# Every second tile fetches its sixteenth block of table rows by single-row copies, issued by SyncE and ScalarE

### What is the reference?

```python
x = x + gnn0(layernorm(x), adj, ...)      # attention over the 2048 nodes, masked by adj
x = x + lns_ffn(layernorm(x), ...)
x = x + gnn1(layernorm(x), adj, ...)      # the second attention, masked by adj
x = x + _L1_ffn_ref(layernorm(x), ...)

def _L1_ffn_ref(x, Wq_pk, pk_keys, Wq, keys_table, values_table, Wo):
    # HEADS = 8, NUM_KEYS = 128, PK_TOPK = FINAL_TOPK = 16, DIM = 128
    q = (x @ Wq).reshape(b, n, HEADS, DIM) * DIM ** (-0.5)
    kv_scores, indices = _pk(x, Wq_pk, pk_keys)       # softmax of the 16 best, their row numbers
    ind = indices + offsets[None, None, :, None]      # offset of the head: h * 16384
    k = einsum('bnhk,bnhkd->bnhd', kv_scores, keys_table[ind])
    v = einsum('bnhk,bnhkd->bnhd', kv_scores, values_table[ind])
    sim = where(causal, einsum('bihd,bjhd->bhij', q, k), neg)
    out = einsum('bhij,bjhd->bhid', softmax(sim), v)
    return out.transpose(0, 2, 1, 3).reshape(b, n, HEADS * DIM) @ Wo
```

### Which lines change?

The tiles whose sixteenth block is copied row by row are now t = 0, 2, 4, ..., 14 of each head (in the first head only 6 to 14). SyncE copies rows 0 to 79 of the block (registers loaded in lots of 32, 32 and 16); ScalarE copies the other 48, 24 in one step and 24 in the next, each 24 as 12 behind the softmax's exponential and 12 at the end of the step, after exp_best. The offsets have three buffers, each with its own semaphore. exp_best moves from the start of a step to the end of the step before. At the end of the second attention the first step of the fourth layer (projection of tile 5, keys and scores of tile 0) is put ahead of the last two groups of normalized rows, and VectorE spreads the weights of tile 1 ahead of the last ELU.

```diff
--- before.py
+++ after.py
@@ -44,11 +44,23 @@
 AHEAD = 4
 ROWS = 2 * RING
 ROW_BYTES = 2 * D * 4
-LOADED = 32
+LOADS = ((0, 32), (32, 64), (64, 80))
+ACT_FROM = 80
+ACT_LOADED = 24
+BY_ROWS = (0, 2, 4, 6, 8, 10, 12, 14)
+
+
+def turned_at(t, first, last):
+    a = t + AHEAD - 1
+    return by_rows(a % T, first and a < T) and not (last and a >= T)
 
 
 def by_rows(t, first):
-    return t % RING == RING - 1 and not (first and t == RING - 1)
+    return t in BY_ROWS and not (first and t <= AHEAD)
+
+
+def buffer_of(t):
+    return BY_ROWS.index(t) % 3
 
 
 
@@ -175,7 +187,7 @@
         pick = sb("pick", [P, TOPK, NCAND])
         rowf = sb("rowf", [P, TOPK])
         rowl = sb("rowl", [P, TOPK])
-        offs = sb("offs", [1, P], I32)
+        offs = sb("offs", [1, 3, P], I32)
         rows = sb("rows", [P, ROWS, TOPK], U32)
         nbest = sb("nbest", [P, 2])
         wexp = sb("wexp", [P, 2, TOPK])
@@ -223,8 +235,9 @@
         qp_full, qp_sb, sim_full, sim_sb, sim_free = sem("qp_full"), sem("qp_sb"), sem("sim_full"), sem("sim_sb"), sem("sim_free")
         best_ready, wexp_ready, rows_full = sem("best_ready"), sem("wexp_ready"), sem("rows_full")
         gathered = [[sem(f"gathered{i}_{q}") for q in range(QUARTERS)] for i in range(RING)]
-        slot_free = sem("slot_free")
-        rowl_full, offs_full, offs_sb, rows_in_sem = sem("rowl_full"), sem("offs_full"), sem("offs_sb"), sem("rows_in_sem")
+        slot_free, last_in = sem("slot_free"), sem("last_in")
+        rowl_full, offs_full, offs_sb = sem("rowl_full"), sem("offs_full"), sem("offs_sb")
+        copied_in = [sem(f"copied_in{i}") for i in range(3)]
         diag_ready, sum_full = sem("diag_ready"), sem("sum_full")
         kv_full, kt_full, kt_sb = sem("kv_full"), sem("kt_full"), sem("kt_sb")
         s_full, nmax_full, prob_full = sem("s_full"), sem("nmax_full"), sem("prob_full")
@@ -260,25 +273,25 @@
             sp.dma_start(wo[:, :], wo_d[0]).then_inc(wo_in, 16)
             table_bytes = table_d.rearrange("r d -> (r d)").bitcast(U8).rearrange("(o n) -> o n", o=1)
 
-            def fetch_rows():
+            def fetch_rows(t):
 
                 sp.wait_ge(offs_sb, 1)
                 sp.sem_inc(offs_sb, -1)
-                for c in range(0, P, LOADED):
+                for lo, hi in LOADS:
                     _, at = nc.values_load_multi_w_load_instructions(
-                        offs[0:1, c:c + LOADED], engines=(mybir.EngineType.SP,), min_val=0, max_val=(HEADS * NKV - 1) * ROW_BYTES,
+                        offs[0:1, buffer_of(t), lo:hi], engines=(mybir.EngineType.SP,), min_val=0, max_val=(HEADS * NKV - 1) * ROW_BYTES,
                         skip_runtime_bounds_check_because="row numbers are sums of a head's offset and two positions")
-                    for i in range(LOADED):
-                        sp.dma_start(ring[c + i:c + i + 1, RING - 1, TOPK - 1, :].bitcast(U8),
-                                     table_bytes[:, bass.ds(at[i], ROW_BYTES)]).then_inc(rows_in_sem, 16)
+                    for i in range(lo, hi):
+                        sp.dma_start(ring[i:i + 1, t % RING, TOPK - 1, :].bitcast(U8),
+                                     table_bytes[:, bass.ds(at[i - lo], ROW_BYTES)]).then_inc(copied_in[buffer_of(t)], 16)
 
             for t in range(T):
                 if by_rows(t, True):
-                    fetch_rows()
+                    fetch_rows(t)
             with sp.Fori(1, HEADS):
                 for t in range(T):
                     if by_rows(t, False):
-                        fetch_rows()
+                        fetch_rows(t)
             sp.wait_ge(out_ready, 1)
             o = out_d.rearrange("(t p) d -> p t d", p=P)
             sp.dma_start(o[:, 0:T - 3, :], xs[:, 0:T - 3, :]).then_inc(out_done, 16)
@@ -321,7 +334,7 @@
                     nc.gpsimd.indirect_dma_start(
                         ring[:, t % RING, k, :], None, table_d,
                         bass.IndirectOffsetOnAxis(ap=rows[:, t % ROWS, k:k + 1], axis=0),
-                    ).then_inc(gathered[t % RING][k // QK], 16)
+                    ).then_inc(last_in if t == T - 1 and k == TOPK - 1 else gathered[t % RING][k // QK], 16)
 
             for t in range(T):
                 gather(t, True)
@@ -833,10 +846,9 @@
 
             def step(t, first, last):
                 a = (t + AHEAD) % T
-                begun = not (first and t == 0)
-                find = begun and not (last and t >= T - AHEAD)
+                find = not (last and t >= T - AHEAD)
                 out = not (first and t < 2)
-                weigh = begun and not (last and t >= T - AHEAD + 1)
+                weigh = not (last and t >= T - AHEAD + 1)
                 if t == T - AHEAD and find:
                     v.tensor_scalar(hoff[:, :], hoff[:, :], float(NKV), None, ALU.add)
                 if find:
@@ -851,8 +863,7 @@
                 v.drain()
                 if find:
                     find_second(a)
-                if begun:
-                    score_max((t - 1) % T)
+                score_max((t - 1) % T)
                 if not (last and t == T - 1):
                     spread((t + 1) % T)
                 v.drain()
@@ -924,14 +935,15 @@
             find_all(4, True)
             normal(3)
             elu_in(4)
-            elu_out(4)
-            normal(4)
 
             dve.wait_ge(p_used, ROW_SLOTS[1] - 1)
             dve.sem_inc(p_used, -(ROW_SLOTS[1] - 1))
+            spread(1)
+            elu_out(4)
             weigh(AHEAD - 1)
+            normal(4)
             v.drain()
-            for t in range(T):
+            for t in range(1, T):
                 step(t, True, False)
             with dve.Fori(1, HEADS - 1):
                 for t in range(T):
@@ -1223,12 +1235,9 @@
             attend(1)
             query_out()
             sim_out(AHEAD)
+            elu_exp(3)
+            exp_best(AHEAD - 1)
             kv_out(0)
-            for g in (3, 4):
-                elu_exp(g)
-                norm_root(*GROUPS[g])
-                rows_in(g)
-                group_out(g)
 
 
             def project_out(t):
@@ -1267,11 +1276,35 @@
                 act.sem_inc(kt_full, -1)
                 s.activation(kT[:, t * P:(t + 1) * P], ps[:, 2, 0:P], ACT.Copy).then_inc(kt_sb, 1)
 
-            def offsets_out():
+            def offsets_out(t):
 
                 act.wait_ge(offs_full, 1)
                 act.sem_inc(offs_full, -1)
-                s.activation(offs[:, :], ps[0:1, 2, 0:P], ACT.Copy, scale=float(ROW_BYTES)).then_inc(offs_sb, 1)
+                s.activation(offs[:, buffer_of(t), :], ps[0:1, 2, 0:P], ACT.Copy, scale=float(ROW_BYTES)).then_inc(offs_sb, 1)
+
+            table_bytes = table_d.rearrange("r d -> (r d)").bitcast(U8).rearrange("(o n) -> o n", o=1)
+
+            def row_numbers(t, lo):
+
+                s.drain()
+                _, at = nc.values_load_multi_w_load_instructions(
+                    offs[0:1, buffer_of(t), lo:lo + ACT_LOADED], engines=(mybir.EngineType.Activation,), min_val=0,
+                    max_val=(HEADS * NKV - 1) * ROW_BYTES,
+                    skip_runtime_bounds_check_because="row numbers are sums of a head's offset and two positions")
+                return at
+
+            def fetch_rows(t, lo, at):
+                for i, row in enumerate(at):
+                    act.dma_start(ring[lo + i:lo + i + 1, t % RING, TOPK - 1, :].bitcast(U8),
+                                  table_bytes[:, bass.ds(row, ROW_BYTES)]).then_inc(copied_in[buffer_of(t)], 16)
+
+            def fetched(t, first, last):
+
+                for part in range(2):
+                    a = t + AHEAD - 1 - part
+                    if by_rows(a % T, first and a < T) and not (last and a >= T):
+                        return a % T, ACT_FROM + part * ACT_LOADED
+                return None
 
             def load_head(h):
                 act.dma_start(wpkq[:, :], wpkq_d[h]).then_inc(head_in, 16)
@@ -1279,23 +1312,23 @@
                 act.dma_start(keyd[DK:2 * DK, NKEY:2 * NKEY], pkk_d[h, DK:2 * DK, :]).then_inc(head_in, 16)
 
             def step(h, t, first, last):
-                if not (last and t >= T - AHEAD + 1):
-                    exp_best((t + AHEAD - 1) % T)
                 if not (last and t >= T - AHEAD - 1):
                     project_out((t + AHEAD + 1) % T)
                 if t + AHEAD + 1 == T - 1 and not last:
 
                     load_head(h + 1)
-                if t % RING == 0 and not (first and t == 0):
-                    offsets_out()
+                if turned_at(t, first, last):
+                    offsets_out((t + AHEAD - 1) % T)
                 if last and t == T - 1:
                     softmax(t - 1)
                     turned_out(t - 1, PARITY[t - 1], t)
                     return
-                if first and t == 0:
-                    key_out(0)
-                    return
                 softmax((t - 1) % T)
+                fetch = fetched(t, first, last)
```

(52 more changed lines are left out.)

### What did one profiled run look like?

The page is one execution under the profiler, slowest core; times in us unless marked ns, Lnnn a source line. Parts: engine busy times, 40 slices in busy tenths (PEclk is TensorE's granted clock), DMA queues, the critical chain, the costliest instruction groups (busy, mean ns, idle before and its releaser), DMA issues. The chain is left out here.

```text
span 2835.4 us, 47902 instructions
## 1 busy us (share of the span) xinstructions
PE 2204.5 (78%) x11489; PEld 1779.6 (63%) x11489; DVE 1866.2 (66%) x6336; ACT 784.0 (28%) x2063; POOL 1933.4 (68%) x2033
## 2 busy tenths in 40 slices
PE   6948678887788777887788777877778777877787
PEld 6948556766566655666566655665566656665665
DVE  6689777766666666657666666656666666666641
ACT  5746422221122212221222122221223112221222
POOL 0003767777777777777777777777777777777774
PEclk8969889999999899998999899999999889988999
DMA  4301333333333333333333333333333333333332
GB/s 155 107 1 31 91 95 108 111 108 108 108 111 108 110 108 110 108 109 108 108 110 108 110 107 111 108 108 109 107 110 109 108 108 110 108 109 107 107 108 78
DMA packets 116173, 293.47 MB, mean 104 GB/s; under 512 B 37600, under 2 KB 49248, under 8 KB 113792
## 3 DMA queue, kind: packets, MB, share of 16 engines
q0 software_dynamic: 96816, 264.50, 32.2%
q1 hardware_dynamic: 14880, 23.22, 2.5%
q10 hardware_dynamic: 4144, 2.17, 0.3%
HBM read 288.69 MB, written 1.05 MB: 102 GB/s over the span
## 5 line engine op out<-in xcount | busy, mean ns | idle before, releaser
L321 POOL DMA_INDIRECT ring<-table,rows x2017 | 1925.8, 955 | 707.7 <-issue 578.3
L1565 PE MATMUL ps<-ring,staged 128*128 128x256 f32 x4096 | 1002.6, 402 | 180.8 <-DMA ring<-table,rows 159.3
L1565 PEld LDWEIGHTS ps<-ring,staged 128*128 128x128 f32 x4096 | 811.1, 201 | 347.1 <-DMA ring<-table,rows 201.4
L807 DVE RECIPROCAL prec<-psum_row 128x1 f32<-128x1 f32 x128 | 20.9, 164 | 502.7 <-DVEq L806 502.4
L1641 PE MATMUL ps<-s2w,work 128*128 128x128 f32 x2176 | 306.3, 288 | 33.9 <-PEq L1639 33.2
L1177 ACT ACTIVATE work<-ps 128x256 f32<-128x256 f32 x128 | 49.2, 384 | 973.5 <-ACTq L1175 973.5
L1641 PEld LDWEIGHTS ps<-s2w,work 128*128 128x128 f32 x2176 | 274.1, 198 | 64.2 <-issue 60.6
L799 DVE TENSOR_REDUCE nmax<-ps 128x1 f32<-128x128 f32 (+7 forms) x127 | 162.6, 1281 | 206.0 <-DVEq L798 204.8
L1610 PE MATMUL ps<-work,qT 128*128 128x512 f32 (+3 forms) x576 | 242.9, 552 | 70.5 <-PEq L1602 67.7
L792 DVE TENSOR_TENSOR staged<-ps,wgt 128x2048 f32<-128x2048 f32 x128 | 291.8, 2280 | 0.2 <-issue 0.2
L1628 PE MATMUL ps<-ident,work 128*128 128x128 f32 x1088 | 188.8, 297 | 42.5 <-PEq L1551 22.2
(11 more groups left out here) (246 smaller groups left out, 2585.5 us busy)
## 6 DMA issues: line engine op xcount, KB each, us to landing
ring<-table SPq DMA_DIRECT2D x3968, 1.0 KB
ring<-table,rows POOLq DMA_INDIRECT x2017, 2.7
staged<-adj_in SPq DMA_DIRECT2D x16, 1024.0 KB, 4.9
xs<-x_in SPq DMA_DIRECT2D x4, 256.0 KB, 6.6
wpkq<-w_pkq ACTq DMA_DIRECT2D x7, 128.0 KB
out<-xs SPq DMA_DIRECT2D x1, 832.0 KB, 5.0
keyd<-pk_keys ACTq DMA_DIRECT2D x14, 32.0 KB
wo<-w_o ACTq DMA_DIRECT2D x7, 64.0 KB, 2.0
```

The source lines that it names most:

```text
L321: nc.gpsimd.indirect_dma_start(ring[:, t % RING, k, :], None, table_d, bass.IndirectOffsetOnAxis(ap=rows[:, t % ROWS, k:k + 1], axis=0),). ...
L1565: ins = m.matmul(to, diag(t)[:, k, :], ring[:, t % RING, k, :], start=(k == 0), stop=(k == TOPK - 1))
```

### How fast was the old version?

| what | value |
|---|---|
| median of 3 runs | 2839.55 us (2838.01 to 2840.1) |
| profiled execution: time, span | 2837.44 us, 2835.4 us |
| TensorE matmul (PE) busy | 2204.5 us, 78% |
| VectorE (DVE) busy | 1866.2 us, 66% |
| GpSimd (POOL) busy | 1933.4 us, 68%, of it 1925.8 us in 2017 indirect DMAs |
| ScalarE (ACT) busy | 784.0 us, 28% |
| mean granted TensorE clock | 0.928 of full speed |

### What was predicted before the run?

GpSimd's gathers were taken to bound the fourth layer: 2839.5 - 37.5 (gathers) - 3 (start hole) + 6 (short pieces that don't fit) = 2805 us, 8 in 10 between 2795 and 2832, with 0.09 for slower.

### Did it help?

Run time went up by 1.6%.

| | before | changed |
|---|---|---|
| median | 2839.05 us (2836.79 to 2840.85) | 2884.43 us (2875.48 to 2890.68) |
| ratio to before, 95% interval | | 1.0161 [1.0148, 1.0173] |
| profiled execution, span | 2835.4 us | 2882.7 us |
| indirect DMAs of GpSimd | 2017 | 1987 |
| copies of one row: SyncE, ScalarE | 3968, 0 | 4880, 2928 |

The account below looks back on a forecast made before the run.

Parts of the forecast that it names:

- The bound: Fourth layer: GpSimd's back-to-back gathers, one every 1.25 us, set the end; TensorE follows and waits for landed rows.
- the gain: GpSimd's stream in the fourth layer: 30 of 2017 gathers go, 30 x 1.25 = 37.5 us off.
- a pause of GpSimd of 8.0 us: Hole at 380 us: the re-ordered end of the second attention may shorten it, counted as 3 us.
- The price of a copy: Issue time: a copy takes SyncE 0.31 us, and ScalarE was assumed to issue alike.
- that of a piece: ScalarE's issue time in a step: 5.4 us for its first piece, 3.8 us for its second.
- Its strongest way to the slow side: ScalarE copies at 0.5 us: second pieces over 3 us late, 3020 us at worst or about 2860 us if mostly hidden.
- The end piece: ScalarE's second piece, 3.8 us against 2.8 us idle before L1238: projection and TensorE about 1.2 us later each step.
- The first piece: ScalarE before L1177: 12 x 0.31 + 24 x 0.07 = 5.4 us against a mean of 7.9 us idle.
- The slack: TensorE's wait for rows, 1.8 us a tile less 0.3 us of shrinking period: 1.5 us, so the delay just fits.

### Why the kernel got slower instead of 34 us faster

**The main cause.** For every second tile, ScalarE's 48 copies of one row and 48 register loads stand in the same stream as the PSUM copies that TensorE waits for, and cost TensorE 2.0 us a step, more than the 1.2 us a step that it had to spare behind GpSimd's gathers. With them left out and everything else kept the kernel took 2790.45 us, against 2884.43 us with them and about 2839 us before the change.

**The bound was read rightly, and so was the gain.** The forecast said that GpSimd's gathers, one every 1.25 us without a pause, set the pace, so that 30 fewer are worth 37.5 us, and it counted 3 us for a pause of GpSimd of 8.0 us near the start of the fourth layer. The re-ordered end of the second attention alone, on the kernel before, took 8.2 us off (ratio 0.9971 [0.9959, 0.9982]). Gathers and start together are 37.5 + 8.2 = 45.7 us, and the changed kernel without ScalarE's copies and loads was 47.6 us faster than before.

**The price of a copy was about right, that of a piece a little low.** In a step ScalarE issues a first piece behind the softmax (a drain, 24 register loads and 12 copies) and an end piece (12 copies). The forecast took SyncE's 0.31 us for ScalarE too; ScalarE takes 0.33 to 0.35 us (12 in 3.92 us, 12 in 4.17 us). Drain and 24 loads take 1.8 us, 12 copies 4.2 us: 6.0 us, where it had 5.4 us. Its strongest way to the slow side, a copy at 0.5 us, is not what happened.

**The end piece: right in mechanism and mean.** It was said to make the projection, and TensorE, about 1.2 us late in each step; the forecast's own figures, 3.8 us against a pause of 2.8 us, give 1.0 us. TensorE's wait there grew from 88.8 to 214.7 us in 123 waits, 1.0 us each. Not in each step, though: before, none was over 0.72 us; after, 28 were still at 0.7 us, in the late steps of a head, and the longest was 3.3 us.

**The first piece: here the forecast failed.** It set 5.4 us against a mean idle time of ScalarE of 7.9 us ahead of the copy of the summed rows, took this for enough room, and counted no delay. It cost TensorE 127.4 us, 1.0 us a step, in two places. Ahead of the copy of the summed rows TensorE's waits grew by 95.9 us: the mean of 7.9 us contained TensorE's own waiting for fetched rows, which vanishes as soon as TensorE lags, and steps with less than the 6 us that the piece takes. Of ScalarE's 128 pauses there before the change 34 were under 6 us, and 60 once TensorE's waits for rows are taken off. One step late in a head (idle time of the engine in brackets), first before, where the rows are late by 1.83 us and the summed rows are copied while TensorE still turns probabilities:

```profile
1485.76 1.99 PE L1565 MATMUL ps<-ring,staged 128*128 128x256 f32 x8 [1.83 <-DMA ring<-table,rows]
1487.60 0.60 PE L1628 MATMUL ps<-ident,work 128*128 128x128 f32 x4
1487.97 0.38 ACT L1177 ACTIVATE work<-ps 128x256 f32<-128x256 f32 x1 [7.21 <-ACTq L1175]
```

then the same step after, where the rows are there, the copies run till 1516.39 us, and TensorE waits for ScalarE instead:

```profile
1512.31 4.08 ACTq L1298 DMA_DIRECT2D ring<-table  x12
1515.22 0.60 PE L1672 MATMUL ps<-ident,work 128*128 128x128 f32 x4
1516.60 0.39 ACT L1189 ACTIVATE work<-ps 128x256 f32<-128x256 f32 x1 [6.12 <-ACTq L1187]
...
1517.13 0.63 PE L1672 MATMUL ps<-ident,work 128*128 128x128 f32 x4 [1.31 <-PEq L1598]
```

The other place is step 0 of a head, which the forecast had not set apart: there the code has the turned probabilities between the softmax and the copy of the summed rows. ScalarE's piece held up TensorE's attention of tile 15 by 4.6 to 5.5 us. With it moved behind that attention the kernel took 2850.71 us, 33.7 us less.

**The slack: too large.** What TensorE had to spare, its waiting for fetched rows, was read as 1.8 us a tile and entered as 1.5 us. The 1.8 us are the wait of the weight loads over 640 us of the kernel; the matmuls behind them waited less in the same stretch, 1.4 us a tile:

```profile
PE ps L1565 <- DMA ring<-table,rows: 45.8, 27, 3.3
```

Over the whole kernel, TensorE's matmuls waited 159.3 us for rows, 1.24 us for each of 128 tiles. Against it stood 1.0 + 1.0 us of delay, not 1.2.

**The sum as measured.** 253.3 us of new waits for ScalarE, less 159.3 us of waiting for rows, less 29.8 us of matmul time (2204.5 to 2174.7 us busy, 29.2 us of it in the weighted sums, an item that I can't explain and that rests on modelled ends), less the 13.8 us by which the first softmax came earlier, are 50.4 us; the spans differ by 47.3 us, and the 3.1 us between the two stay open.

**It is the sum of both pieces, and its step is steep.** With the 12 copies of either piece left out the kernel took 2791 to 2792 us, as without any copy by ScalarE: a delay of TensorE that stays behind the gathers costs nothing. With two of 12 copies fewer in each end piece it took 2809.96 us. So the piece that fits and the one that doesn't lie within a few copies of each other, and 8 chances in 10 for 2795 to 2832 us were too many for a slack of 1.5 us against a delay of 1.2 us, both rough.

**Issuing is not counted as busy.** ScalarE is busy 780.5 us on the page after and 784.0 us before, as if nothing had been added. The 2928 copies alone are 2928 x 0.33 = 966 us of its stream, and drain and loads of 122 pieces some 220 us.

The Trainium skill, "DMA: Bandwidth & Descriptors", section "Issuing engines are not separate DMA queues", says that starting DMAs on several engines at once saves only the time that the sequencer takes to initiate them. The trace agrees: what ScalarE took over of the copies is such issue time, 0.33 to 0.35 us each, and it fell on the engine that TensorE waits for. The Trainium skill, "Perfetto Trace Analysis", section "DMA Optimizations", says that balancing DMAs over sync, scalar and GpSimd may help where generating descriptors is the bottleneck. The runs here show when it does and when not: a gain of 47.6 us over the kernel before, 8.2 us of it the re-ordered start's, with SyncE copying 80 rows of the block and the other 48 not fetched at all, and 94.0 us lost again when ScalarE fetches those 48.

### What carries over to other kernels?

Idle time of an engine that evicts for TensorE is room only for work that ends before the next result is ready; compare a piece with the shortest gap at its exact place in each kind of step, and take off the part of the gap that is only another engine's waiting for the bound that you are about to lift. Add up all delays of one step before setting them against the slack, and read the slack of the waiting engine over the whole kernel, from its matmuls' row rather than its weight loads'. DMA issues and register loads don't show as busy time: cost them from the sequencer's rows.

### What did the runs show of the chip that I had not expected?

A kernel bound by the gathers repeats closely, one bound by TensorE's chain doesn't. With ScalarE's copies and loads left out four runs took 2789.64 to 2790.82 us, at a mean granted clock of 0.938 to 0.942. The changed kernel took 2875.48 to 2890.68 us. With the first piece of step 0 moved behind the attention, five runs took 2842.69 to 2857.84 us, in the order of their clock: 2842.69 us at 0.931, 2850.71 us at 0.928, 2857.84 us at 0.925. With two copies fewer in each end piece, one run took 2800.78 us at 0.931 and another 2824.18 us at 0.926. In the changed kernel the order is not so clean: 2875.48 us at 0.925, 2883.4 us at 0.926, 2890.68 us at 0.923. Whether the time of a kernel bound by TensorE follows the granted clock was not tested.
